# Attention passes of a four-layer graph network: scans one round and values two rounds later, with more score, value and sum buffers

**Trace summary.** The page is one execution under the profiler, slowest core; times in us unless marked ns, Lnnn a source line. Parts: engine busy times, 40 slices in busy tenths (PEclk is TensorE's granted clock), DMA queues, the critical chain, the costliest instruction groups (busy, mean ns, idle before and its releaser), DMA issues. The chain is left out here.

```text
span 9286.6 us, 113158 instructions
## 1 busy us (share of the span) xinstructions
PE 4855.8 (52%) x32954; PEld 3961.5 (43%) x32954; DVE 4446.3 (48%) x16073; ACT 1984.9 (21%) x4736; POOL 5327.3 (57%) x5311
## 2 busy tenths in 40 slices
PE   4577767765666553666655555554333334423222
PEld 3344444445555553656653444443233333322221
DVE  9666666656666564232223566655444443211113
ACT  9133333311111113111111111111222222211110
POOL 0355555536666654666664666664466665566665
PEclk9788888878788875555556676776666667755555
DMA  0111111135555552555554666664244444233333
GB/s 13 27 35 35 35 35 34 35 79 144 143 140 142 140 129 62 118 116 119 118 114 123 186 183 187 190 184 126 83 139 137 137 137 120 76 92 95 92 92 82
DMA packets 1304023, 992.26 MB, mean 107 GB/s; under 512 B 287714, under 2 KB 1192996, under 8 KB 1303412
## 3 DMA queue, kind: packets, MB, share of 16 engines
q0 software_dynamic: 183088, 354.04, 15.8%
q1 hardware_dynamic: 700995, 378.73, 14.6%
q10 hardware_dynamic: 419328, 252.26, 10.3%
HBM read 615.45 MB, written 368.89 MB: 106 GB/s over the span
## 5 line engine op out<-in xcount | busy, mean ns | idle before, releaser
L1000 POOL DMA_INDIRECT l_rows<-tab,by_src x1664 | 1671.1, 1004 | 1023.4 <-issue 469.5
L802 POOL DMA_INDIRECT sorted_dst<-pay,place_i x783 | 832.0, 1063 | 812.9 <-DVE place_i L725 598.3
L1000 POOL DMA_INDIRECT l_rows<-tab,by_dst x832 | 881.6, 1060 | 592.1 <-DVE l_val L1254 278.1
L1000 POOL DMA_INDIRECT l3a_rows<-tab,by_dst x832 | 802.4, 964 | 436.1 <-issue 221.9
L1000 POOL DMA_INDIRECT l3b_rows<-tab,by_dst x832 | 796.3, 957 | 419.0 <-issue 242.0
L1453 PE MATMUL l3b_ps_o<-l3b_rows,l3b_sel 128*128 128x128 f32 x1664 | 345.4, 384 | 847.2 <-issue 441.3
L1147 PE MATMUL l_ps_z<-l_win,l_sel_t 128*128 128x128 f32 x3328 | 761.8, 356 | 43.8 <-issue 15.8
L1193 ACT ACTIVATE l_sums<-l_ps_o 128x528 f32<-128x528 f32 (+1 forms) x416 | 257.0, 618 | 2079.8 <-remote 1207.1
L1453 PEld LDWEIGHTS l3b_ps_o<-l3b_rows,l3b_sel 128*128 128x128 f32 x1664 | 310.6, 285 | 882.4 <-issue 489.7
L1137 PE MATMUL l_ps_p<-ident,l_weight 16*128 16x16 f32 (+1 forms) x416 | 108.7, 261 | 1088.1 <-ACT l_weight L1199 679.1
L1480 DVE TENSOR_SCALAR l3b_sel<-iota,by_dst 128x128 f32<-128x128 f16 x832 | 183.9, 297 | 1006.5 <-remote 845.8
(11 more groups left out here) (428 smaller groups left out, 12979.9 us busy)
## 6 DMA issues: line engine op xcount, KB each, us to landing
parts<-l_sums ACTq DMA_DIRECT2D x416, 264.0 KB
l_win<-win SPq DMA_DIRECT2D x1664, 64.0 KB
parts<-l3a_sums SPq DMA_DIRECT2D x208, 512.0 KB
l_row<-slot_rows ACTq DMA_DIRECT2D x624, 128.0 KB
parts<-l_sums ACTq DMA_DIRECT2D x208, 272.0 KB
parts<-l3b_sums SPq DMA_DIRECT2D x208, 256.0 KB
low_bc<-lo_rows SPq DMA_DIRECT2D x194, 256.0 KB
l_rows<-tab,by_src POOLq DMA_INDIRECT x1664
```

Of the source, the lines that this page charges most:

```text
L802: pool.indirect_dma_start(sorted_dst, bass.IndirectOffsetOnAxis(ap=place_i[:, 4 * DST + s % 4, g:g + 1], axis=0), pay[:, col(s, g), :], No ...
L1000: pool.indirect_dma_start(rows[:, q, g, :], None, table, bass.IndirectOffsetOnAxis(ap=index[:, k * G + g:k * G + g + 1], axis=0))\
```

**Timings so far.**

| | before |
|---|---|
| time, median of 3 runs | 9266.24 us (9263.22 to 9310.4) |
| profiled execution, its own time | 9288.32 us |
| its span | 9286.6 us |
| granted TensorE clock, mean | 0.698 |
| busy share of the span: TensorE, VectorE, ScalarE, GpSimd | 52%, 48%, 21%, 57% |

**Computes.**

```python
# layer 0, 4 heads of 32 (layer 2 has 8 heads of 16, and relu(Q)[row] * relu(K)[col] in place of e * att)
e = leaky_relu(x_l[src] + x_r[dst], 0.2)
logits = einsum('ehc,hc->eh', e, att)
m = segment_max(logits, dst)
p = exp(logits - m[dst])
denom = segment_sum(p, dst)
out = segment_sum(x_l[src] * (p / denom[dst])[:, :, None], dst)
```

**Modification.** The two scans, the subtraction and the copy of the edge tops move from the turn k-2 to k-3, the exponential and what follows it one turn later too, the multiplication of the values from k-3 to k-5, the sums from k-4 to k-6, and the store from k-5 to k-7. There are two banks of turned scores in place of one, three value buffers in place of two, and the sums go through three PSUM buffers of two tiles each, with two evictions a round, in place of two buffers of four tiles with one eviction. The row buffers (8), windows (4), slots and runs (6) and sums in SBUF (4) stay as they are.

```diff
+OP = 3
+VB = 3
-        val = kit.sb(f"{name}_val", [P, 2, G, w])
+        val = kit.sb(f"{name}_val", [P, VB, G, w])
-        ps_s = kit.ps(f"{name}_ps_s", [hg, P])
+        ps_s = [kit.ps(f"{name}_ps_s{i}", [hg, P]) for i in range(2)]
-        ps_o = [kit.ps(f"{name}_ps_o{i}", [P, 2, 512]) for i in range(2)]
+        ps_o = [kit.ps(f"{name}_ps_o{i}", [P, 2 * w]) for i in range(OP)]
...
         def _(pe):
-                    wait_count(pe, diff_done, j)
-                    pe.transpose(ps_s, score[:, j % 2], c.ident[:]).then_inc(score_ps, 1)
-                if 0 <= k - 3 < GROUPS:
-                    j = k - 3
+                    wait_count(pe, diff_done, j - 1)
+                    pe.transpose(ps_s[j % 2], score[:, j % 2], c.ident[:]).then_inc(score_ps, 1)
+                if 0 <= k - 4 < GROUPS:
+                    j = k - 4
                     pe.wait_ge(exp_done, j + 1)
...
-                if 0 <= k - 4 < GROUPS:
-                    j = k - 4
+                if 0 <= k - 6 < GROUPS:
+                    j = k - 6
                     pe.wait_ge(val_done, j + 1)
-                    wait_count(pe, sums_done, j - 1)
-                    for g in range(G):
-                        mm = pe.matmul(ps_o[j % 2][:, g // 2, g % 2 * w:(g % 2 + 1) * w], sel[:, j % 3, g],
-                                       val[:, j % 2, g], start=True, stop=True)
-                    mm.then_inc(sums_ps, 1)
+                    for h in range(2):
+                        m = 2 * j + h
+                        wait_count(pe, sums_done, m - OP + 1)
+                        for i in range(2):
+                            mm = pe.matmul(ps_o[m % OP][:, i * w:(i + 1) * w], sel[:, j % 3, 2 * h + i],
+                                           val[:, j % VB, 2 * h + i], start=True, stop=True)
+                        mm.then_inc(sums_ps, 1)
...
         def _(act):
-                if 0 <= k - 5 < GROUPS:
-                    j = k - 5
-                    act.wait_ge(sums_done, j + 1)
+                if 0 <= k - 7 < GROUPS:
+                    j = k - 7
+                    act.wait_ge(sums_done, 2 * j + 2)
                     act.dma_start(part_rows(c, w, j), sums[:, j % OB]).then_inc(stored[j % OB], 16)
...
+                if 0 <= k - 4 < GROUPS:
+                    j = k - 4
+                    act.wait_ge(weight_ps, j + 1)
+                    wait_count(act, sums_ps, 2 * (j - VB + 1))
+                    act.activation(val[:, j % VB, :, D:w], ps_p, ACT.Copy).then_inc(weight_done, 1)
+                if 0 <= k - 6 < GROUPS:
+                    j = k - 6
+                    wait_count(act, stored[j % OB], 16 * (j // OB))
+                    for h in range(2):
+                        m = 2 * j + h
+                        act.wait_ge(sums_ps, m + 1)
+                        act.activation(sums[:, j % OB, 2 * h:2 * h + 2].rearrange("p g w -> p (g w)"), ps_o[m % OP],
+                                       ACT.Copy).then_inc(sums_done, 1)
                 if 0 <= k - 3 < GROUPS:
                     j = k - 3
-                    act.wait_ge(weight_ps, j + 1)
-                    wait_count(act, sums_ps, j - 1)
-                    act.activation(val[:, j % 2, :, D:w], ps_p, ACT.Copy).then_inc(weight_done, 1)
-                if 0 <= k - 4 < GROUPS:
-                    j = k - 4
-                    act.wait_ge(sums_ps, j + 1)
-                    wait_count(act, stored[j % OB], 16 * (j // OB))
-                    act.activation(sums[:, j % OB].rearrange("p (i g) w -> p i (g w)", i=2),
-                                   ps_o[j % 2][:, :, 0:2 * w], ACT.Copy).then_inc(sums_done, 1)
-                if 0 <= k - 2 < GROUPS:
-                    j = k - 2
                     act.wait_ge(diff_done, j + 1)
                     wait_count(act, weight_ps, j - 1)
                     act.activation(weight[:, j % 2], diff[:, j % 2], ACT.Exp).then_inc(exp_done, 1)
...
         def _(dve):
-                if 0 <= k - 2 < GROUPS:
-                    j = k - 2
+                if 0 <= k - 3 < GROUPS:
+                    j = k - 3
                     dve.wait_ge(score_ps, j + 1)
                     dve.wait_ge(run_in[j % RB], 16 * (j // RB + 1))
-                    dve.tensor_tensor_scan(prefix[:, j % 2], run[:, j % RB, 0:P], ps_s, -BIG, ALU.add, ALU.max)\
+                    dve.tensor_tensor_scan(prefix[:, j % 2], run[:, j % RB, 0:P], ps_s[j % 2], -BIG, ALU.add, ALU.max)\
...
-                if 0 <= k - 3 < GROUPS:
-                    j = k - 3
-                    wait_count(dve, sums_ps, j - 2)
+                if 0 <= k - 5 < GROUPS:
+                    j = k - 5
+                    wait_count(dve, sums_ps, 2 * (j - 2))
                     for g in range(G):
                         dve.tensor_single_scalar(sel[:, j % 3, g], c.iota16[:, 0:P],
                                                  slot[:, j * G + g:j * G + g + 1], ALU.is_equal)
...
-                if 0 <= k - 3 < GROUPS:
-                    j = k - 3
+                if 0 <= k - 5 < GROUPS:
+                    j = k - 5
                     dve.wait_ge(weight_done, j + 1)
-                    dve.tensor_tensor(val[:, j % 2, :, 0:D].rearrange("p g (h d) -> p g h d", h=heads),
+                    dve.tensor_tensor(val[:, j % VB, :, 0:D].rearrange("p g (h d) -> p g h d", h=heads),
```

More of the change, by code:

```diff
@@ L1126, in _ @@
         def _(pe):
-            for k in range(GROUPS + 4):
+            for k in range(GROUPS + 6):
                 if 0 <= k - 2 < GROUPS:
@@ L1168, in _ @@
                 fetch_row(k)
-            for k in range(GROUPS + 5):
+            for k in range(GROUPS + 7):
                 if k + RB - 2 < GROUPS:
                     fetch_row(k + RB - 2)
-                if 0 <= k - 5 < GROUPS:
-                    j = k - 5
-                    act.wait_ge(sums_done, j + 1)
+                if 0 <= k - 7 < GROUPS:
+                    j = k - 7
+                    act.wait_ge(sums_done, 2 * j + 2)
                     act.dma_start(part_rows(c, w, j), sums[:, j % OB]).then_inc(stored[j % OB], 16)
@@ L1208, in _ @@
                 carry_masks(dve, c, key, masks)
-            for k in range(-1, GROUPS + 4):
+            for k in range(-1, GROUPS + 5):
                 if k + 1 < GROUPS:
@@ L1245, in _ @@
                                                  slot[:, j * G + g:j * G + g + 1], ALU.is_equal)
-                if 0 <= k - 2 < GROUPS:
-                    j = k - 2
+                if 0 <= k - 3 < GROUPS:
+                    j = k - 3
                     dve.wait_ge(top_done, j + 1)
                     wait_count(dve, exp_done, j - 1)
-                    dve.tensor_tensor(diff[:, j % 2], ps_s, top[:, j % 2], ALU.subtract).then_inc(diff_done, 1)
-                if 0 <= k - 3 < GROUPS:
-                    j = k - 3
+                    dve.tensor_tensor(diff[:, j % 2], ps_s[j % 2], top[:, j % 2], ALU.subtract).then_inc(diff_done, 1)
+                if 0 <= k - 5 < GROUPS:
+                    j = k - 5
                     dve.wait_ge(weight_done, j + 1)
-                    dve.tensor_tensor(val[:, j % 2, :, 0:D].rearrange("p g (h d) -> p g h d", h=heads),
+                    dve.tensor_tensor(val[:, j % VB, :, 0:D].rearrange("p g (h d) -> p g h d", h=heads),
                                       rows[:, j % RING, :, v0:v0 + D].rearrange("p g (h d) -> p g h d", h=heads),
-                                      replicate(val[:, j % 2, :, D:w], 3, width), ALU.mult).then_inc(val_done, 1)
+                                      replicate(val[:, j % VB, :, D:w], 3, width), ALU.mult).then_inc(val_done, 1)
                 if 0 <= k - 1 < GROUPS:
```

**Effect.** The kernel now needs 0.79% more time.

| | before | after |
|---|---|---|
| time, median of 13 runs each | 9275.48 us | 9359.05 us |
| ratio, 95% interval | | 1.0079 (1.0059 to 1.010) |
| profiled execution, its own time / span | 9288.32 / 9286.6 us | 9365.0 / 9363.3 us |

The change costs about 0.8%, where 9206 us was forecast; the time lies above the range. In the profiled pair 36 us of the difference lie in layer 0's pass and 19 us in layer 2's, each taken from the first gather to the last multiplication of values (1420.8 to 1456.9 us, 1403.3 to 1422.2 us).

A forecast was written before the change was run, and what follows sets the result against it. The prediction took attention rounds of 6.5 us to be held mainly by VectorE's waits on transfers, which would stay. From 9266 us it took 70 for shorter TensorE waits and added 10 for extra turns: 9206 us, range 9070 to 9310.

The forecast's parts named there:

- The largest idle time on VectorE: Before the forward scan: 146.3 us of 800 (layer 0), 131.7 of 600 (layer 2), put down to transfers, expected to stay.
- the short wait on TensorE in the turn after a stall: Both attention passes: 69 us in layer 0 plus 70 in layer 2, 139 at most; half counted, 70 us gained.
- layer 0's term: Waits of 13.1 us (turned scores) plus 28.0 us (no releaser), 41 of 800 us, making 69 over some 1350 us.
- Two evictions: Evictions of the sums each round in place of one: more load on ScalarE, said not to be the limit.
- Two more turns at the end: Extra turns at the end of each attention pass, costing about 10 us in all.
- The strongest way to the other side: GpSimd gathers six, not eight, groups ahead: 0.3 us more on 416 rounds, 9390 us; slower by over 0.5%: chance 0.16.

**Why the prediction was wrong.**

The forecast was 9206 us, 0.6% faster; measured were 9359 us against 9275 us, a ratio of 1.0079 (1.0059 to 1.010), slower.

The main cause of the measured loss is that the scans, and all that hangs on them, run one turn later beside GpSimd's gathers. With only the sums in halves the kernel took 1.0021 (1.0005 to 1.0037) of the time before; with the scans and all stages behind them one turn later as well (values included, with a second bank of scores and a third value buffer) it took 1.0070 (1.0051 to 1.0088); the values' second turn brought it to 1.0079, which is no clear difference. The largest piece of that step is that VectorE no longer meets TensorE at the scan: with one wait that holds it there, and nothing else altered, the ratio fell from 1.0070 to 1.0039 (1.0023 to 1.0055), where the intervals just touch, and in the full change from 1.0079 to 1.0058, where they overlap. Both fell, so I take the effect as real, but its size is uncertain. What is left over the split sums, 1.0039 against 1.0021, fits the longer way from the scores to the values that free a row buffer, but the intervals overlap, and the second bank and the third buffer weren't tried apart from it. That the same order is no loss without the gathers is shown by one run each: 8153 us against 8192 us. Why VectorE's running ahead costs time beside the gathers stays open.

Point by point:

- **The largest idle time on VectorE is behind transfers (run bounds, slots, stores), and should stay.** The first half failed. The profile called the releaser "remote" or named a DMA, and I took that for a transfer. The semaphore updates in the trace are TensorE's own, in all 41 of the waits over 5 us, and up to 9 us (layer 0) and 12 us (layer 2) behind the recorded end of its matmuls. With the gathers left out these waits are gone (turns from 6.78 to 4.03 us in layer 0, 3.7 us of idle time ahead of 50 scans), while the DMA engines carry more than before. The second half held only as an amount: the waits left the scan and came back elsewhere, as the next point tells. The Trainium skill, Perfetto Trace Analysis, "Summary: the profiler window per engine type", says that TensorE's end is an estimate. The trace bears out that it can't be read as the time of the report: in the change one half of the sums is recorded as over at 2624 us and reported at 2629.8 us. Whether the matmuls themselves ended late isn't shown.
- **What the change can take away is the short wait on TensorE in the turn after a stall, 139 us at most, half of it kept.** This is the step that put the sum on the wrong side. The change took away every wait ahead of the scan, 292.8 us of 1250 in layer 0, and got none of it: the waits ahead of the slot masks rose from 197.6 to 421.2 us and 93.0 us came up ahead of the score. VectorE only comes sooner to the next place where it needs TensorE. A gain of this kind exists where no gathers run: there layer 0's turn falls from 4.03 to 3.88 us, 31 us over the pass, and layer 2's stays at 3.87 us, by one run of each. Only 0.07 us of those 0.15 us is idle time ahead of the scan; the rest isn't explained. The sum also took 28.0 us without a releaser into layer 0's term and left layer 2's, 28.0 us as well, out, which would have put it further down.
- **Two evictions load ScalarE more but it isn't the limit.** The sum had it at zero, and the split alone costs 0.21% (0.05 to 0.37%), some 19 us, about a quarter of the loss.
- **Two more turns at the end cost about 10 us.** By the one profile of each kernel they don't show at the end: the tail, from the values of group 197 to the last ones, was 3 and 6 us shorter. From the first gather to the values of group 10 layer 0's pass took 128.7 us instead of 109.6 us, and layer 2's 115.3 us instead of 109.3 us, 25 us in all; but the kernel with the sums split alone, which has no later turn, took 118.4 and 116.2 us there, so some 9 us of them are left for the later turns. The steady turns cost more: 0.11 and 0.10 us on each of the 187 between, 39 us. Start, turns and tail make the 55 us by which the two passes are longer, of 84 us between the medians; the profiles don't place the rest.
- **The strongest way to the other side: row buffers come free two turns later, and stalls reach GpSimd sooner.** The side was right, its mechanism was not. With six buffers in place of eight the kernel before got quicker, 0.9969 (0.9956 to 0.9981), and with ten and nine in the change it stayed at 1.0096. It was priced at 0.3 us a turn, and 0.1 us was measured. A long wait often ends 1 to 2 us after GpSimd has filled its buffers and stopped, 25 of 28 in layer 2 and 9 of 13 in layer 0 of the kernel before, and with fewer buffers it stops sooner. That reading fits the gain with six buffers, but it is argued and not shown: GpSimd also stops because VectorE waits. Why gathers in flight hold up TensorE's reports is not shown either.

The granted clock doesn't carry the loss. It was 0.81 of full speed in layer 0's pass before, 0.78 after and 1.00 without gathers; but with VectorE held at the scan in the full change it stayed at 0.78 while the turn fell from 6.89 to 6.79 us, and in layer 2 it was 0.71 before and after while the turn grew from 6.67 to 6.77 us. In the kernel before it fell to the lower level (1.2 of 2.4 GHz) at 2603 us, 3 us into a stall of TensorE that began at 2600 us.

**What to carry to other kernels.**

A wait that is taken away at one meeting point of two engines comes back at the next one, unless the engine that comes late gets its work done sooner; find out first which of the two is late, and what else runs while it is. When a profile says "remote", or names a DMA of another tile, look whether the semaphore is one of a DMA at all. Where gathers pace a loop, leave them out once to see what the rest can do, before reordering the rest; and try fewer buffers as well as more.

**What the runs showed of the hardware.**

- TensorE's semaphore updates come late while GpSimd's indirect gathers run: up to 9 us behind the recorded matmuls in layer 0 and 12 us in layer 2, with reports of several stages then coming out within 0.15 us. With no gathers in the pass every one of them came 0.01 us behind, and VectorE had no wait over 2.5 us in 187 turns; with them it had 84 in layer 0 (328 us). The mechanism is not shown.
- One indirect gather of 128 rows takes GpSimd 1.26 us from start to start, in layer 0 (528 bytes a row) as in layer 2 (1024 bytes), so by this estimate a turn can't be shorter than 5.04 us on average beside them (four gathers a turn); all the kernels with gathers stand at 6.4 us or more.
- Six row buffers are better than eight here, 0.9969 (0.9956 to 0.9981) of the time, by the profiles mostly in layer 2: 6.43 against 6.67 us a turn, where the profiled execution with six was the quickest of ten.
